# Layer 0 feed-forward: half-row up products, means by a two-column product, transposition out ahead of the down product

### What is the reference?

```python
for l in range(L):
    f = jnp.fft.rfft(x, axis=1, norm='ortho')
    w = (cw[l, :, :, 0] + 1j * cw[l, :, :, 1])[None]
    y = jnp.fft.irfft(f * w, n=seq_len, axis=1, norm='ortho')
    x = _ln(y + x, fln_w[l], fln_b[l])
    h = jax.nn.gelu(jnp.einsum('bsh,hf->bsf', x, d1_w[l]) + d1_b[l], approximate=False)
    h = jnp.einsum('bsf,fh->bsh', h, d2_w[l]) + d2_b[l]
    x = _ln(h + x, iln_w[l], iln_b[l])
```

### What was edited?

Each up product reads only the 64 rows that hold its own tile's features, with the matching 64 rows of the weights, and the four run in the order in which the two halves alternate. Behind each transposition out, a product of the same stationary rows with a new 128 x 2 tile (-1/64 on one half of each column) writes minus the mean of each token into eight unused columns of the down product's PSUM tile; VectorE copies these 100 x 8 values to SBUF and adds them, in place of a sum over 100 x 512 and a multiply-add. In layer 0, TensorE takes the transposition out of i-3 ahead of the down product of i-2.

```diff
--- before.py
+++ after.py
@@ -103,6 +103,7 @@
         X = XC[:].rearrange("p b h u -> p (b h u)").rearrange("p (t h) -> p t h", h=HID)
         EYE = sb(ctx, "EYE", [P, P])
         NHALF = sb(ctx, "NHALF", [P, GT])
+        MEANS = sb(ctx, "MEANS", [P, 2])
         EPS_T, EPS_L = sb(ctx, "EPS_T", [P, GT]), sb(ctx, "EPS_L", [P, GT])
         D1Z = sb(ctx, "D1Z", [P, LAYERS, 2, DFF])
         D2 = sb(ctx, "D2", [P, LAYERS, 2, HID])
@@ -376,6 +377,10 @@
             def _(dve):
                 nc.vector.memset(D1Z[:], 0.0).then_inc(sem("cleared"), 1)
                 nc.vector.memset(ONES[:], 1.0)
+                for half in range(2):
+                    own = slice(half * HID, (half + 1) * HID)
+                    nc.vector.memset(MEANS[own, half:half + 1], -1.0 / HID)
+                    nc.vector.memset(MEANS[own, 1 - half:2 - half], 0.0)
                 for tile, value in ((NHALF, -0.5), (EPS_T, EPS_TOK), (EPS_L, EPS_LN)):
                     nc.vector.memset(tile[:], value)
 
@@ -594,7 +599,10 @@
                         dve.wait_ge(sem("f_rt"), gb + g + 1)
                         if late(g):
                             dve.wait_ge(sem("f_norm1"), gb + g - 1)
-                        centre(1, PR[:], g, b)
+                        nc.vector.tensor_copy(SUM[b][:, 1, :], PY[b][0:S, NC:NC + GT]).then_inc(sem("f_sum1"), 1)
+                        dve.wait_ge(sem("f_sum1"), gb + g + 1)
+                        nc.vector.tensor_tensor(CEN[b][:, 1], PR[:], SUM[b][:, 1, :].unsqueeze(2).broadcast_to([S, GT, HID]),
+                                                ALU.add).then_inc(sem("f_cen1"), 1)
 
                     def affine_out(g, b):
 
@@ -640,7 +648,7 @@
                         if late(g):
                             act.wait_ge(sem("f_y"), gb + g - 1)
                         for i in range(4):
-                            par, c = divmod(i, 2)
+                            c, par = divmod(i, 2)
                             act.wait_ge(sem("f_h"), 4 * (gb + g) + i + 1)
                             nc.scalar.activation(G[b][:, par, c, :], PH[i][:, 0:NC], ACT.Gelu,
                                                  bias=D1B[:, l, c:c + 1]).then_inc(sem("f_gelu"), 1)
@@ -681,16 +689,18 @@
                     def up(g, b):
                         pe.wait_ge(sem("f_xt_sb"), gb + g + 1)
                         for i in range(4):
-                            par, c = divmod(i, 2)
+                            c, par = divmod(i, 2)
+                            own = slice(par * HID, (par + 1) * HID)
                             if not first(g):
                                 pe.wait_ge(sem("f_gelu"), 4 * (gb + g) + i - 3)
-                            nc.tensor.matmul(PH[i][:, 0:NC], D1Z[:, l, par, c * P:(c + 1) * P], XT[b][:],
+                            nc.tensor.matmul(PH[i][:, 0:NC], D1Z[own, l, par, c * P:(c + 1) * P], XT[b][own],
                                              start=True, stop=True).then_inc(sem("f_h"), 1)
 
                     def down(g, b):
                         pe.wait_ge(sem("f_gelu"), 4 * (gb + g) + 4)
                         if late(g):
                             pe.wait_ge(sem("f_r"), gb + g - 1)
+                            pe.wait_ge(sem("f_cen1"), gb + g - 1)
                         for c in range(2):
                             for par in range(2):
                                 last = nc.tensor.matmul(PY[b][par * HID:(par + 1) * HID, 0:NC], D2[:, l, c, :],
@@ -702,13 +712,15 @@
                         if not first(g):
                             pe.wait_ge(sem("f_cen1"), gb + g)
                         for p in range(GT // 2):
-                            last = nc.tensor.transpose(PR[:, 2 * p:2 * p + 2, :], R[b][:, p * S:(p + 1) * S],
-                                                       EYE[:])
+                            rows = R[b][:, p * S:(p + 1) * S]
+                            nc.tensor.transpose(PR[:, 2 * p:2 * p + 2, :], rows, EYE[:])
+                            last = nc.tensor.matmul(PY[b][0:S, NC + 2 * p:NC + 2 * p + 2], rows, MEANS[:],
+                                                    start=True, stop=True)
                         last.then_inc(sem("f_rt"), 1)
                     if last_layer:
                         pipelined(pe, count, 2, [(transpose_in, 0), (up, 0), (transpose_out, 1), (down, 0)])
                     else:
-                        pipelined(pe, count, 2, [(transpose_in, 1), (down, 2), (transpose_out, 3), (up, 1)])
+                        pipelined(pe, count, 2, [(transpose_in, 1), (transpose_out, 3), (down, 2), (up, 1)])
 
 
         def expert_norm_vector(dve, PT):
```

### What did one profiled run look like?

The page is one execution under the profiler, slowest core; times in us unless marked ns, Lnnn a source line. Parts: engine busy times, 40 slices in busy tenths (PEclk is TensorE's granted clock), DMA queues, the critical chain, the costliest instruction groups (busy, mean ns, idle before and its releaser), DMA issues. The chain is left out here.

```text
span 1434.0 us, 34484 instructions
## 1 busy us (share of the span) xinstructions
PE 1222.7 (85%) x12943; PEld 817.9 (57%) x12943; DVE 974.3 (68%) x1805; ACT 889.9 (62%) x1532; POOL 565.7 (39%) x612
## 2 busy tenths in 40 slices
PE   0051779976599999999999999998999999999998
PEld 0041754464377777777777777884444444444443
DVE  2348659844566666677777776665778777778784
ACT  2010027612377777777777777785778777778775
POOL 6777018921111222222222222103555555655653
PEclk9999989988699999999999999998999999999999
DMA  4620220020000000000000000000000000000000
GB/s 56 126 64 21 68 77 1 0 86 23 1 2 2 2 0 0 0 0 0 0 0 0 0 0 0 1 2 1 7 7 9 10 6 6 11 6 6 11 6 12
DMA packets 52793, 22.60 MB, mean 16 GB/s; under 512 B 35070, under 2 KB 50852, under 8 KB 52708
## 3 DMA queue, kind: packets, MB, share of 16 engines
q1 hardware_dynamic: 49535, 18.53, 5.7%
q0 software_dynamic: 3200, 3.28, 1.2%
HBM read 18.37 MB, written 3.43 MB: 15 GB/s over the span
## 5 line engine op out<-in xcount | busy, mean ns | idle before, releaser
L1483 ACT ACTIVATE m_G<-m_PH,B1S,SC 128x400 f32<-128x400 f32 x512 | 309.2, 689 | 70.2 <-PE m_PH L1526 70.2
L1069 ACT ACTIVATE a_AT<-a_PS,SC 100x800 f32<-100x800 f32 x256 | 237.2, 927 | 49.5 <-PE a_PS L1116 45.1
L897 DVE TENSOR_TENSOR a_TS<-a_PTT,a_TS 64x400 f16<-64x400 f32 x256 | 146.4, 572 | 86.9 <-ACT a_TS L1048 82.9
L1116 PE MATMUL a_PS<-a_TS,a_H 128*64 128x200 f16 (+1 forms) x2048 | 200.1, 250 | 0.0
L1116 PE MATMUL a_PS<-a_TS,a_L 128*64 128x200 f16 (+1 forms) x2048 | 200.0, 250 | 0.0
L1204 PE MATMUL a_PO<-a_AT,a_U 100*64 100x200 f32 x2048 | 196.3, 333 | 0.0
L1541 PE MATMUL m_PY<-m_G,W2S 128*64 128x400 f32 x1024 | 194.7, 502 | 0.0
L1445 POOL TENSOR_TENSOR m_ACC<-m_ACC,m_YW 128x400 f32<-128x400 f32 x112 | 116.8, 1042 | 141.5 <-DVE m_YW L1384 141.5
L1525 PE MATMUL m_PH<-m_H,W1S 128*128 128x400 f16 x512 | 172.6, 337 | 0.0
L1526 PE MATMUL m_PH<-m_L,W1S 128*128 128x400 f16 x512 | 171.8, 336 | 0.0
L1048 ACT CAST a_TS<-a_PTT 64x400 f16<-64x400 f32 x256 | 123.8, 484 | 65.2 <-PE a_PTT L1116 62.1
(11 more groups left out here) (229 smaller groups left out, 2313.4 us busy)
## 6 DMA issues: line engine op xcount, KB each, us to landing
T<-kernels_dram SPq DMA_DIRECT2D x32, 312.5 KB
out_dram<-m_OUT SPq DMA_DIRECT2D x16, 200.0 KB
Z<-in_L_tok_item_emb_dram,IDX POOLq DMA_INDIRECT x100, 3.2
W1N<-in_L_ffn_W_dram SPq DMA_DIRECT2D x2, 512.0 KB
POS<-in_L_tok_pos_emb_dram SPq DMA_DIRECT2D x2, 350.0 KB
W1R<-in_L_ffn_W_dram SPq DMA_DIRECT2D x1, 512.0 KB
W2S<-in_L_ffn_W_dram SPq DMA_DIRECT2D x1, 512.0 KB
D1Z<-in_L_tok_d_w_dram SPq DMA_DIRECT2D x2, 128.0 KB
```

Of the source, the lines that this page charges most:

```text
L897: nc.vector.tensor_tensor(ts[other, h % 2, :], PTT[own, 0:NC], ts[own, h % 2, :], ALU.subtract).then_inc(sem("a_tlow"), 1)
L1069: nc.scalar.activation(AT[k][:], PS[k % 2][0:S, :, 0:NC], ACT.Tanh, scale=SC[0:S, 0:1]).then_inc(sem("a_tanh"), 1)
L1116: last = nc.tensor.matmul(out[lo:hi], w[:, lo:hi], x, **flags)
L1483: nc.scalar.activation(G[e % 2][:, k, c, :], PH[i][:, 0:NC], ACT.Gelu, bias=B1S[:, e, c:c + 1], scale=SC[:, 2:3]).then_inc(sem("m_gelu"), 1)
```

### How long did it take before?

| | |
|---|---|
| time, median of 3 runs (lowest, highest) | 1434.92 us (1434.32, 1435.38) |
| the profiled execution's own time, and its span | 1435.94 us, 1434.0 us |
| TensorE matmul busy | 1222.7 us, 85% |
| TensorE weight load busy | 817.9 us, 57% |
| VectorE busy | 974.3 us, 68% |
| ScalarE busy | 889.9 us, 62% |
| GpSimd busy | 565.7 us, 39% |
| up products of this code, first and last start | 201.0 us, 351.7 us |

### What was expected?

The prediction took a two-step loop of about 11.2 us as the bound; later GELUs add 0.95 us per step, 12 us over some 13 steps, and the drain returns about 1: 1446 us, range 1437 to 1454.

### Faster or slower?

Run time went up by 0.71%.

| | before | after |
|---|---|---|
| time, median of 4 runs (lowest, highest) | 1435.15 us (1434.32, 1437.24) | 1445.87 us (1445.18, 1446.58) |
| span of the profiled execution | 1434.0 us | 1443.5 us |
| first scale to last scale of layer 0, 15 steps | 84.8 us | 97.8 us |

The ratio is 1.0071, with a 95% interval of 1.0057 to 1.0084: the change makes the kernel slower by 10.7 us. The trace puts it where the diff acts. The 15 steps from scale to scale grew by 13.0 us; the stage began 1.1 us earlier, its drain and the rest of layer 1 up to the attention block gave back 3.2 us, and everything behind that differs by 0.8 us.

The account below looks back on a forecast made before the run.

Parts of the forecast that it names:

- which loop: Layer 0's changed stage: scale, GELUs, two squares, sum of squares, GpSimd's power, scale again; about 11.2 us for two steps.
- opening statement: Changed stage: 12 steps in 65 us, some 5.5 us each, with VectorE, GpSimd and ScalarE all nearly full.
- the saved sum on VectorE: VectorE: a 0.69 us sum becomes a small copy, about 0.55 us less per step, only lengthening its wait for GpSimd.
- The half-row up products: TensorE: eight up records may shrink from 2.85 to about 1.6 us; ScalarE keeps its own pace after the first GELU.
- The size of the order's cost: TensorE's up starts near 243.8 instead of 241.86; GELUs come 1.9 us later, adding 0.95 us per step.
- The prediction's 12 us for the loop: Layer 0's stage: 0.95 us more per step over some 13 steps in which all stages run, 12 us.
- 1 us for the drain: End of the stage: the drain gives back about 1 us of the 12 us added.
- The other side: TensorE's transposition out finds its residual early, the step falls towards 5.3 us, kernel 1431 us; chance of faster 0.14.

### Why the prediction had the time right and part of its make-up wrong

**The main cause.** What makes the kernel slower is, before all, TensorE's new order of stages. With the order alone the kernel took 1441.15 us against 1435.59; with everything but the order it took 1436.43, no different from before within the measurement (there the gain of the half-row up products and the cost of the mean products cancel, see below). The transposition out needs the residual, which VectorE ends 2.57 us behind the scale. In the new order TensorE waits for it (1.30 us idle at 257.73), although the down product's GELUs ended 1.7 us before the residual does, and then down and up both come late. The up product feeds the GELUs, and ScalarE does the squares of a later group only behind them; those squares close, over the sum, the power and the scale, a loop of two steps. The loop grew from 11.10 to 12.16 us at full clock, and single changes add up to it: the order alone made it 12.14 (1.04 more), the mean products made it 0.51 longer (12.14 to 12.65 on full rows, 11.65 to 12.16 on half rows), and in the new order the half rows made it 0.49 shorter (12.14 to 11.65, 12.65 to 12.16). The 0.5 us of the means is what they put between the start of the transposition out and the start of the down product, 1.08 us in place of 0.58. A second part came on top of that: TensorE's granted clock fell to half three times behind idle time, and three pairs of steps took 13.8 and 15.1 us instead of 12.16. In device time the order alone cost 5.6 us, the half rows on top of it 1.1 more (a shorter loop, but a lower clock), and the mean products on top of both 4.0, which makes the 10.7.

**That the order would cost, and by which loop: right.** The prediction followed scale, GELUs, two squares, sum of squares, power and scale over two steps, and put 11.2 us on it; 11.1 were measured. It placed the wait of the transposition out for the residual, and the delay of the GELUs behind it. With the order alone two steps took 12.14 us. Another limit lies close below the loop: with the half rows alone, whose GELUs are 0.56 us shorter, two steps still took 11.03 us, and GpSimd's list started again every 5.52 us with only short gaps. The prediction's opening statement that VectorE, GpSimd and ScalarE are all nearly full holds for the first two (66.44 and 65.61 of 76 us) and not for ScalarE (54.21).

**That the saved sum on VectorE would bring nothing: right.** The 0.69 us sum became a 0.16 us copy, and VectorE's wait for GpSimd ahead of the scale grew from 0.20 to 0.72 us. The stage's speed is set by a chain that does not hold that sum. The means were not free, though: their products stand on TensorE between the residual and the down product, which is in the chain.

**The half-row up products: the products right, the GELUs wrong.** The eight up records shrank from 2.85 to 1.61 us, as forecast from the down products on two column halves. The Trainium skill's page "TensorE: Matmul & The Clock Gate", in its part "Packing small matmuls — row/col tiling", says that products in different row groups of the array run at the same time; the trace agrees, with 1.61 us against 2.85. The prediction then held that ScalarE goes at its own pace behind the first GELU anyway, and left the GELUs out of the loop's growth. They had been waiting for the up products: four took 2.61 us before and 2.05 after. In the new order that 0.56 us belongs to the loop: with half rows taken back in the changed kernel, two steps went from 12.16 to 12.65 us. In the old order the half rows saved only 0.07 us of two steps.

**The size of the order's cost: too large.** The prediction had the GELUs 1.9 us later and 0.95 us more for each step, 12 us in all. The first GELU came 1.61 us later (6.23 us behind the scale instead of 4.62): the transposition with its mean products took 1.08 us where 1.4 were put, and the way from down to up 1.49 where 1.6 were put. Less the 0.56 us of the GELUs that leaves 1.05 us for two steps, 0.53 us for one, which is the 12.16 against 11.1. Over 13 steps it is 7 us, not 12; the trace's 15 steps, less what the clock cost, grew by 5.5.

**The clock: not in the sum at all.** In the changed kernel the granted clock of 214 to 290 us was 0.89, before it was 1.00. The pair at the first fall took 13.8 us and those at the other two 15.1, together 7.5 us more than three pairs of 12.16. With two useless products put into TensorE's gap the clock stayed at 1.00 and the kernel took 1439.25 us, 3.4 us above the kernel before, where the change stands 10.7 above it. So about 7 us of the 10.7 are the clock's. The prediction's 12 us for the loop, 5 too many, stand against 7 us left out for the clock and some 2 us more given back than the 1 it had; the errors nearly cancel, and that the time of 1446 us fits so well is luck.

**What brings the clock down.** In these traces it took both the new order and the short up products. With the half rows alone TensorE was busy 59.69 of 76 us and kept its clock; with the order alone it kept it too; with both it fell, with the mean products and without them. Ahead of the first fall TensorE did 1.00 us of work in 3 us; the same stretch with the half rows alone had 1.79. The two parts of the change leave idle time in two places: the half rows alone leave 1.13 us ahead of the transposition in, the order alone 1.03 ahead of the transposition out, and the change leaves up to 1.24 and 1.30, with only 0.56 us of work between. The Trainium skill's page "TensorE: Matmul & The Clock Gate", under "HAM oscillation — how this bites in real kernels", tells of a kernel that waits between groups of products, falls back to the half clock, and pays for the return each time. The trace agrees in that (clock 0.50 at 244 to 247 us, down product 2.93 us); what is waited for here is not a DMA but VectorE, and no single wait ahead of a fall was over 1.31 us. What decides is not settled. The pair of waits alone does not: at 255 to 258 us it stood at 1.24 and 1.30 us and the clock stayed at 1.00, while at the first fall it was 0.70 and 1.30; with the order and the half rows together a stretch of 3 us with 1.02 us of work passed at 1.00 as well. Nor do the runs tell the spread of the idle time from its amount: over two steps at full clock the change was busy 9.27 of 12.16 us, the order with the half rows 8.26 of 11.65, the half rows alone 8.73 of 11.03.

**What was given back.** The prediction had 1 us for the drain; between the last scale of layer 0 and the attention block the changed kernel gave back 3.2 us. With the half rows alone the kernel was 2.1 us faster than before. There the 15 steps took 1.0 us less but began 1.1 us later, so that the last scale stood where it had been (282.50 us for 282.43) and the gain lies behind it, in the drain and layer 1's two groups; it was not taken apart. With the mean products added to the half rows, in the old order, the kernel took 3.0 us more than with the half rows alone, and with the means and the order on full rows 3.8 us more than with the order alone: the means on TensorE cost more than the sum that they saved on VectorE.

**The other side.** The forecast's best case for a faster kernel was a transposition that finds its residual ready, for 1431 us. At full clock the residual was not ready: between 214 and 290 us TensorE waited for it ahead of 8 of 11 transpositions out, 9.4 us in all. The three that found it ready each stood behind a down product that the half clock had slowed (2.56 to 2.93 us). Nor did the step show room to fall to 5.3 us: with the half rows alone, where TensorE's products do not wait for the residual, it was 5.52 us, and the kernel took 1433.47.

### What carries over to other kernels?

Where engines run fixed lists of stages, a reordering is priced by one question for each engine: what does the stage moved forward wait for, and what now stands behind that wait which did not before. Follow the late start through the other engines' lists until it comes back to where it began, over two steps if need be, and count every member of that loop at its new length, those that have become shorter too. Then look at the idle time that is left on TensorE: if it is bunched, compare the granted clock of the stretch, and try the kernel once with useless products in the gap to tell what the clock costs.

### What did the runs show of the hardware?

- More work can be faster: two products of 256 columns per step, read by nobody, took the granted clock from 0.89 to 1.00 and the kernel from 10.7 to 3.4 us above the one before.
- TensorE's busy share of a stage, as the profile counts it, does not show whether the clock fell: with the half rows alone it was busy 59.69 of 76 us at 1.00, with the change 60.55 of 76 us at 0.89, as the latter is counted up by products at half rate. Over two steps at full clock the shares are 0.79 and 0.76.
- The clock fell to half behind waits of 0.70 and 1.30 us with 0.56 us of work between them, and on another pass it stayed at full behind 1.24 and 1.30.
- A two-column product of 32-bit floats is not free. With its two weight loads of 128 x 100 it shows as two records of 0.21 us, and four of them stretch the four transpositions that they stand between to 1.08 us, from 0.58 us with the order alone.
